# Products h*C shared with GpSimd over seven buffers, the y sum two steps later on TensorE, and u*D put into PSUM first

### What is the reference?

```python
# x: (4, 4096, 1024), D_INNER = 2048, D_STATE = 16
x_and_res = x @ W_in;  xi, res = split(x_and_res)
xi = silu(causal_conv4(xi) + conv_b)                 # u
Bm, Cm = split(xi @ W_xproj)
delta = softplus(xi @ W_dt + b_dt);  A = -exp(A_log)
def step(h, (u_i, d_i, B_i, C_i)):
    h = h * exp(d_i * A) + d_i * B_i * u_i           # 16 states for each channel
    y_i = sum_over_states(h * C_i)
y = (scan(step) + xi * D_param) * silu(res)
x = layernorm(x + y @ W_out)
x = layernorm(x + mixture_of_experts_top2(x))        # the kernel's tail
```

### Which lines change?

In the real half, the products with n = 1, 6 and 11 of each quarter are made by GpSimd, in place, three steps after it has made that step's d*u*B; VectorE makes the other 13. One ring of seven tiles `hb` takes the place of three d*u*B buffers and two product buffers: d*u*B, the state of a GpSimd step (or of any warm step) and the product are in the same tile, which comes free when TensorE has added it. TensorE adds the product of two steps earlier, after the step's dense stage; ScalarE evicts a dense stage one step later. ScalarE writes u*D into `YB` at the start of a quarter and TensorE accumulates onto it, so `combine` is one multiply, now at n = 1. The cast of u to bf16 (`xib`) goes to ScalarE for the warm chunks and stays on GpSimd in two halves for the real ones. silu(u) is done in two halves (steps 13 and 26 in the real half), the delta projections of real chunks are spread over steps 39 to 60, and d turns over six quarter tiles where it had two chunk tiles. The tail takes 8 residual tiles early, before 10.

```diff
-NPRE = 10
+NPRE = 8
-NB = 3
-NY = 2
+NB = 7
+LAG = 3
+LAGY = 2
+NCOMB = 1
+ND = 6
+POOL_N = (1, 6, 11)
+def bc_step(k):
+    return 38 if k + 1 >= PK else 30 + shift(k)
 def dt_step(k, c):
+    if k + 1 >= PK:
+        return 39 + (23 * c) // 16
     return 46 + c if k == 0 else 32 + (29 * c) // 16
+    def buffer_free(e, st):
+        p = st - NB
+        if p >= NR0:
+            e.wait_ge(s_ya, p - NR0 + 1)
+        elif p >= 0:
+            e.wait_ge(s_car, p + 1)
...
 # GpSimd
+        def product(st):
+            r, n = st - NR0, st % NST
+            ge.wait_ge(s_scan, st + 1)
+            ge.wait_ge(s_car, st + 1)
+            ge.tensor_tensor(ct3(hb[st % NB][:]), ct3(hb[st % NB][:]),
+                             bcl[n][:, TA:2 * TA].rearrange("p (o t) -> p o t", o=1)
+                             .broadcast_to([128, QC, TA]), ALU.mult).then_inc(s_yp, 1)
-            if s == 28 + shift(k) and k + 1 < NK:
-                cast_u(k + 1)
+            if PK <= k + 1 < NK and s in (22, 36):
+                cast_u(k + 1, s // 36)
-            if st >= NB:
-                ge.wait_ge(s_scan, st - NB + 1)
-            ge.tensor_tensor(ct3(dBu[st % NB][:])[:, :, 1:TA], ct3(du[q % 2][:])[:, :, 1:TA],
+            buffer_free(ge, st)
+            ge.tensor_tensor(ct3(hb[st % NB][:])[:, :, 1:TA], ct3(du[q % 2][:])[:, :, 1:TA],
...
+            if st - LAG >= NR0 and on_pool(st - LAG - NR0):
+                product(st - LAG)
             if q + 1 < NQ:
-                if n == (11 if k == 0 else 8):
+                if n == (11 if k == 0 else 6):
                     prepare(q + 1)
-                if n == 13:
+                if n == 15:
                     carry_in(q + 1)
...
 # TensorE
+        def sum_y(st):
+            if st < NR0:
+                return
+            r, n = st - NR0, st % NST
+            product_done(te, r)
+            if n == 0:
+                te.wait_ge(s_yd, r // NST + 1)
+            for zb in range(2):
+                mm = te.matmul(YB[:, zb * 512:(zb + 1) * 512], sid128[:],
+                               hb[st % NB][:, zb * 512:(zb + 1) * 512],
+                               start=False, stop=(n == NST - 1), skip_group_check=True)
+            mm.then_inc(s_ya, 1)
         for k in range(-1, NK):
             for s in range(NSTEP):
                 for key in stage_at(k, s):
                     run(key)
-                if k >= 0 and is_real(k):
-                    ... (the same two matmuls on ym, for this step)
+                sum_y(k * NSTEP + s - LAGY)
...
 # ScalarE
-        def silu_u(k):
-            se.wait_ge(s_ev, USE[("cv", k, 7)] + 1)
-            for qd in range(4):
+        def silu_u(k, half):
+            se.wait_ge(s_ev, USE[("cv", k, 4 * half + 3)] + 1)
+            for qd in (2 * half, 2 * half + 1):
                 se.activation(out=quarter(u_b[k % 2], qd), in_=quarter(u_b[k % 2], qd),
                               func=AF.Silu).then_inc(s_u, 1)
+            if not is_real(k):
+                if k >= 1:
+                    se.wait_ge(s_mm, USE[("dt", k - 1, CT - 1)] + 1)
+                for qd in (2 * half, 2 * half + 1):
+                    se.wait_ge(s_u, 4 * k + qd + 1)
+                    se.activation(out=quarter(xib, qd), in_=quarter(u_b[k % 2], qd),
+                                  func=AF.Copy).then_inc(s_xib, 1)
 def decay(st):
             if st >= NR0 + 2:
-                se.wait_ge(s_ym, st - NR0 - 1)
-                se.wait_ge(s_car, st - 1)
+                if on_pool(st - 2 - NR0):
+                    se.wait_ge(s_scan, st - 1)
+                else:
+                    se.wait_ge(s_ym, n_dve(st - 2 - NR0))
+                    se.wait_ge(s_car, st - 1)
+        def seed_y(q):
+            k, qd, r = q // 4, q % 4, q - 4 * PK
+            if r == 0:
+                se.wait_ge(s_scan, max(t for t in range(NR0) if decay_slot(t) == 2) + 1)
+            else:
+                se.wait_ge(s_g, r)
+            for c in range(QC):
+                ct = qd * QC + c
+                ins = se.activation(out=YB[:, c * TA:(c + 1) * TA],
+                                    in_=u_b[k % 2][:, ct * TA:(ct + 1) * TA],
+                                    func=AF.Copy, scale=Dp_c[:, ct:ct + 1])
+            ins.then_inc(s_yd, 1)
         def dense(k, s):
+            if s > 0:
+                for key in stage_at(k, s - 1):
+                    evac(key)
             softplus_at(k, s)
-            for key in stage_at(k, s):
-                evac(key)
             if k + 1 < NK:
-                if s == 26 + shift(k):
-                    silu_u(k + 1)
+                for half in range(2):
+                    if s == (13 if half == 0 and k + 1 >= PK else 26) + shift(k):
+                        silu_u(k + 1, half)
...
 # VectorE
         def combine(q):
             ve.wait_ge(s_ya, NST * (r + 1))
-            for c in range(QC):
-                ... (scalar_tensor_tensor: YB = u * D + YB)
             ve.wait_ge(s_sr, r + 1)
             ve.tensor_tensor(g_b[r % 2][:], YB, quarter(sres, qd), ALU.mult).then_inc(s_g, 1)
-            hout = dec[b] if r >= 0 else h_b[st % 2][:]
-            ve.tensor_tensor_scan(out=hout, data0=dec[b], data1=dBu[st % NB][:], initial=0.0,
+            by_dve = r >= 0 and not on_pool(r)
+            hout = dec[b] if by_dve else hb[st % NB][:]
+            ve.tensor_tensor_scan(out=hout, data0=dec[b], data1=hb[st % NB][:], initial=0.0,
                                   op0=ALU.mult, op1=ALU.add).then_inc(s_scan, 1)
-            if r >= NST and n == 0:
+            if r >= NST and n == NCOMB:
                 combine(q - 1)
-            if r >= 0:
+            if by_dve:
                 ve.wait_ge(s_scan, st + 1)
-                if r >= NY:
-                    ve.wait_ge(s_ya, r - NY + 1)
-                ve.tensor_tensor(ct3(ym[r % NY][:]), ct3(dec[b]),
+                ve.tensor_tensor(ct3(hb[st % NB][:]), ct3(dec[b]),
...
```

More of the change, by code:

```diff
@@ L88, in stage_at @@
             out.append(("cv", k + 1, f // 3))
-        if f == 30:
+        if s == bc_step(k):
             out.append(("bc", k + 1, 0))
@@ L138, with on_pool, n_pool, n_dve @@
 DEPTH = {"x": NX, "cv": NCV, "dt": NDT}
+def on_pool(r):
+    return r % NST in POOL_N
+def n_pool(r):
+    return r // NST * len(POOL_N) + sum(r % NST >= n for n in POOL_N)
+def n_dve(r):
+    return r + 1 - n_pool(r)
 def decay_slot(st):
@@ L204, in build_nc @@
     xib = sf("xib", [128, CT * TA], BF16)
-    d_b = [sf(f"d{i}", [128, CT * TA], F32) for i in range(2)]
+    dring = sf("dring", [128, ND * QW], F32)
     flag_col = sf("flag_col", [128, 1], F32)
@@ L216, in build_nc @@
     du = [sf(f"du{i}", [128, QW], F32) for i in range(2)]
-    dBu = [sf(f"dBu{i}", [128, QW], F32) for i in range(NB)]
-    ym = [sf(f"ym{i}", [128, QW], F32) for i in range(NY)]
-    h_b = ym[0:2]
+    hb = [sf(f"hb{i}", [128, QW], F32) for i in range(NB)]
     bcl = [sf(f"bcl{i}", [128, 2 * TA], F32) for i in range(NST)]
@@ L288, in build_nc @@
     YB = PP[:, 2 * QW:3 * QW]
+    d_of = lambda q: dring[:, (q + 2) % ND * QW:((q + 2) % ND + 1) * QW]
     quarter = lambda buf, qd: buf[:, qd * QW:(qd + 1) * QW]
@@ L310, in build_nc @@
     s_xib = S("s_xib")
+    s_xibr = S("s_xibr")
     s_d = S("s_d")
@@ L327, in build_nc @@
     s_ym = S("s_ym")
+    s_yp = S("s_yp")
+    s_yd = S("s_yd")
+    s_bits = S("s_bits")
     s_ya = S("s_ya")
-    s_cb = S("s_cb")
     s_g = S("s_g")
@@ L342, in build_nc @@
     s_eps = S("s_eps")
-    s_onef = S("s_onef")
     s_bsp = S("s_bsp")
@@ L404, in weights_here, with u_cast, product_done @@
             e.wait_ge(s_w[r][i], 16 * (j // DEPTH[r] + 1 - lead_stores[r][i]))
+    def u_cast(e, k):
+        if is_real(k):
+            e.wait_ge(s_xibr, 4 * (k - PK + 1))
+        else:
+            e.wait_ge(s_xib, 4 * (k + 1))
+    def product_done(e, r):
+        if on_pool(r):
+            e.wait_ge(s_yp, n_pool(r))
+        else:
+            e.wait_ge(s_ym, n_dve(r))
+    def buffer_free(e, st):
[4 more added lines that the diff above has]
+            e.wait_ge(s_car, p + 1)
     def load_g(sy, j):
@@ L428, in cast_weights, with cast_u @@
             ge.dma_start(out=wslot[r][j % dep], in_=wsrc[r][i]).then_inc(s_wc[r][j % dep], 16)
-        def cast_u(k):
-            if k >= 1:
-                ge.wait_ge(s_mm, USE[("dt", k - 1, CT - 1)] + 1)
-            for qd in range(4):
+        def cast_u(k, half):
+            ge.wait_ge(s_mm, USE[("dt", k - 1, CT - 1)] + 1)
+            for qd in (2 * half, 2 * half + 1):
                 ge.wait_ge(s_u, 4 * k + qd + 1)
-                ge.tensor_copy(quarter(xib, qd), quarter(u_b[k % 2], qd)).then_inc(s_xib, 1)
+                ge.tensor_copy(quarter(xib, qd), quarter(u_b[k % 2], qd)).then_inc(s_xibr, 1)
+        def product(st):
[5 more added lines that the diff above has]
+                             .broadcast_to([128, QC, TA]), ALU.mult).then_inc(s_yp, 1)
         def prepare(q):
@@ L443, in prepare @@
                 ge.wait_ge(s_hc, q - 1)
```

(116 more changed lines are left out.)

4 lines of the change are left out of this document (removed).

### Where does the old version spend its time?

How to read it: one execution, slowest core, us unless ns; L and a number is a source line. 1 busy time by engine, 2 the same in 40 slices (tenths; PEclk the granted TensorE clock), 3 DMA queues, 4 the chain that set the end, 5 groups by cost and what they waited for, 6 DMA issues and landing times.

```text
span 4180.7 us, 57142 instructions; the slowest of 8 cores (4144.2 to 4180.7 us)
## 1 busy us (share of the span) xinstructions
PE 2602.5 (62%) x12729; PEld 1469.4 (35%) x12773; DVE 3273.6 (78%) x2187; ACT 2131.3 (51%) x4876; POOL 2779.7 (66%) x1556
## 2 busy tenths in 40 slices
PE   3354444444444467777777878777787765777870
PEld 2243332333323343343444434334443321333430
DVE  1678888888888898878889989898998999552226
ACT  2566666666666665445454555546455444210215
POOL 1889999999999986656667666666766766011003
PEclk7686776767767689999999999999999999988995
DMA  7653545635444346663736537455441312215876
GB/s 160 169 178 113 162 116 170 162 114 167 118 142 129 89 142 116 146 137 82 161 89 166 152 81 170 102 144 141 108 121 58 86 40 94 94 57 188 293 252 239
DMA packets 197736, 569.58 MB, mean 136 GB/s; under 512 B 21624, under 2 KB 87928, under 8 KB 175248
## 3 DMA queue, kind: packets, MB, share of 16 engines
q1 hardware_dynamic: 164736, 433.44, 33.8%
q0 software_dynamic: 32656, 132.36, 15.2%
HBM read 529.25 MB, written 154.14 MB: 163 GB/s over the span
## 4 chain that ended last, share of the span: by engine, by line
DVE 38%; issue 26%; POOL 11%; PE 10%; DMA 8%; ACT 3%; DVEq 1%; another core or an unknown queue 1%; SPq 0%; POOLq 0%; ACTq 0%
DVE PP L944 23%; DVE ym L944 9%; POOL dBu L524 8%; PE PP L1182 3%; DVE ym L954 2%; DMA RA<-wbd 2%; DMA r<-xs 2%; PE PP L1076 2%; PE PP L730 2%; DMA RA<-wbx 1%; PE PP L1133 1%; DVE PP L920 1%; PE PP L712 1%; POOL xib L435 1%; PE PP L682 1%
## 5 line engine op out<-in xcount | busy, mean ns | idle before, releaser
L524 POOL TENSOR_TENSOR dBu<-du,bcl 128x1020 f32<-128x1020 f32 x1024 | 2377.2, 2345 | 450.4 <-DVE PP L944 449.7
L944 DVE TENSOR_TENSOR_SCAN ym<-PP,dBu 128x1024 f32<-128x1024 f32 x512 | 1168.4, 2289 | 288.7 <-POOL dBu L524 266.8
L730 PE MATMUL PP<-ym,sid 128*128 128x512 f32 x2048 | 1046.5, 637 | 492.6 <-DVE ym L954 492.6
L944 DVE TENSOR_TENSOR_SCAN PP<-PP,dBu 128x1024 f32<-128x1024 f32 x512 | 1171.6, 2288 | 64.6 <-POOL dBu L524 52.4
L819 ACT ACTIVATE PP<-d,negA 128x1020 f32<-128x1020 f32 x1024 | 1124.9, 1099 | 2.3 <-issue 1.2
L712 PE MATMUL PP<-xib,RA 128*128 128x256 bf16 x4096 | 575.2, 303 | 315.6 <-ACT d L773 210.2
L954 DVE TENSOR_TENSOR ym<-PP,bcl 128x1024 f32<-128x1024 f32 x512 | 626.8, 1224 | 116.4 <-DVE PP L944 78.7
L730 PEld LDWEIGHTS PP<-ym,sid 128*128 128x128 f32 x2048 | 364.3, 198 | 974.5 <-issue 972.1
L712 PEld LDWEIGHTS PP<-xib,RA 128*128 128x128 bf16 x4096 | 434.4, 108 | 502.3 <-issue 416.8
L831 ACT ACTIVATE carry<-PP 128x4 f32<-128x4 f32 x512 | 88.1, 172 | 857.3 <-DVE ym L954 857.0
L682 PE MATMUL PP<-xb,RA 128*128 128x256 bf16 x3072 | 446.2, 308 | 105.2 <-ACT d L773 37.9
(11 more groups left out here) (153 smaller groups left out, 1839.8 us busy)
## 6 DMA issues: line engine op xcount, KB each, us to landing
RA<-wbd SPq DMA_DIRECT2D x120, 1024.0 KB, 6.6
RA<-wbx SPq DMA_DIRECT2D x184, 512.0 KB, 4.2
bcl<-bc_hbm SPq DMA_DIRECT2D x128, 256.0 KB, 6.5
wre<-Wre POOLq DMA_DIRECT2D x16, 2048.0 KB, 17.4
RA<-wbc SPq DMA_DIRECT2D x120, 256.0 KB, 3.1
ys<-r SPq DMA_DIRECT2D x48, 512.0 KB, 9.2
xs<-g SPq DMA_DIRECT2D x26, 768.0 KB, 7.4
bcl<-bc_hbm SPq DMA_DIRECT2D x128, 128.0 KB, 5.6
```

What stands on the lines that cost most here:

```text
L524: ge.tensor_tensor(ct3(dBu[st % NB][:])[:, :, 1:TA], ct3(du[q % 2][:])[:, :, 1:TA], bcl[n][:, 1:TA].rearrange("p (o t) -> p o t", o=1) .br ...
L730: mm = te.matmul(YB[:, zb * 512:(zb + 1) * 512], sid128[:], ym[r % NY][:, zb * 512:(zb + 1) * 512], start=(n == 0), stop=(n == NST - 1))
L944: ve.tensor_tensor_scan(out=hout, data0=dec[b], data1=dBu[st % NB][:], initial=0.0, op0=ALU.mult, op1=ALU.add).then_inc(s_scan, 1)
```

### How fast was the old version?

| | before |
|---|---|
| time, median of 3 | 4190.38 us (4180.21 to 4202.65) |
| the profiled execution, time / span of its slowest core | 4182.21 / 4180.7 us |
| spans of the eight cores | 4144.2 to 4180.7 us |
| granted TensorE clock, mean of each core | 0.844 to 0.849 |
| busy: VectorE, GpSimd, TensorE, ScalarE | 78%, 66%, 62%, 51% |
| GpSimd busy, 160 to 1400 us (warm half) | 1186.72 of 1240 us |
| VectorE busy, 1440 to 3460 us (real half) | 1826.03 of 2020 us |

### What was predicted before the run?

VectorE was taken to bound the real half and GpSimd the warm half. Savings of 185 us and 55 us from 4190 us gave 3950 us, stated as 3955 us, with a range of 3880 to 4050 us.

### What happened to the run time?

The edit saved 5.1% of the run time.

| | before | after |
|---|---|---|
| time, median | 4193.08 us (4 runs) | 3976.63 us (4 runs, 3967.05 to 3985.93) |
| ratio | 1 | 0.9486, 95% interval 0.9451 to 0.9520 |
| span of the profiled execution's slowest core | 4180.7 us | 3973.6 us |
| granted TensorE clock, mean of each core | 0.844 to 0.849 | 0.825 to 0.831 |

The kernel became 216 us faster; 3955 us were forecast, in a range of 3880 to 4050.

The account below looks back on a forecast made before the run.

Parts of the forecast that it names:

- the 185 forecast: Real half: a quarter costs 57.6 us after the change, 5.8 us less, so 32 quarters save 185 us.
- VectorE sets the pace of the real half: Real half: VectorE bounds it at 63.4 us a quarter, 60.5 us its own work and 2.9 us waits.
- GpSimd, forecast to be busy for 49 us of a quarter: Real half: GpSimd has room for three more products; with preparation and casts its work comes to 49 us a quarter.
- u\*D written by ScalarE: Real half, quarter's end: four u*D operations and the multiply, about 2.9 us on VectorE, become a multiply of some 1.3 us.
- GpSimd bounds the warm half: Warm half: GpSimd takes 1,398 us for 512 steps; moving its 8.3 us cast in eight chunks to ScalarE saves some 55 us.
- VectorE's own work in a quarter: Real half: 13 steps of 3.60 us, 3 of 2.29 us and a multiply of some 1.3 us make 55.0 us.
- The waits, forecast at 2.6 us in a quarter: Real half: VectorE's waits stay near their 2.9 us a quarter, at 2.6 us, though `combine` can wait for a y sum.
- The strongest counter-case: Real half: TensorE and ScalarE set 4.4 us a step, half 2,250 us, kernel some 4,360 us; slower by over 0.5%: 0.04.

### Why was the prediction right?

The forecast was 3955 us and the kernel took 3977; of 235 us expected, 216 came. The causes that it named held. The closeness of the total is in part luck: the real half gave 118 us of the 185 forecast, and gains that were not in the sum covered some of the rest. What it stood on, point by point:

- **VectorE sets the pace of the real half, and three of sixteen products less in each quarter shorten it.** Right, and the largest single part of the measured outcome: with those products put back on VectorE and all else left, the kernel took 4077 us, a ratio to the kernel before of 0.9699 (0.9651 to 0.9747) against 0.9486 for the whole change. That is 89 us of the 216. GpSimd, forecast to be busy for 49 us of a quarter, was so for 48.7 (1,560 us by 32), and made VectorE wait only once in the real half, for 1.1 us.
- **u\*D written by ScalarE takes four operations from VectorE.** Right: put back alone, the kernel took 4042 us, ratio 0.9644 (0.9584 to 0.9703), 66 us by the ratio and 46 us by the real half in the trace.
- **GpSimd bounds the warm half, and the cast of u moved off it saves 55 us.** Right: the warm half went from 1398 to 1338 us, and back to 1394.5 with the cast alone put back, where the kernel took 4031 and 4033 us. The deeper ring of buffers, kept in those runs, gave the warm half 3 us. The number had a gap in its working: 8.3 us in each of eight chunks are 66 us, and the forecast took 55 without a reason. One of the eight casts moved comes before the first scan; seven of 8.3 us are 58 us, near the 60 measured.
- **VectorE's own work in a quarter, forecast at 55.0 us.** It was 53.7 us (1,915 us of the real half without 196 us of waits, by 32). The step with a product takes 3.53 us and not 3.60, the step without one 2.2 us and not 2.29; why the pauses between the two instructions became shorter was not looked into.
- **The waits, forecast at 2.6 us in a quarter.** This is the mis-sized term. The forecast had them stay near what they were; they had been 3.2 us (102 us in all) and became 6.1 us: against the forecast 113 us more over the real half, against 42 us gained on the line above. So the real half gained 118 us where 185 were forecast, or 141 us in the mean of the eight cores. An unforecast 18 us at the start (first scan at 106 us, not 125), 5 us more in the warm half and 10 us behind the last scan made up part of it.

What the waits consist of, by the trace and the runs. First, `combine` for the y sum: 70 us. The forecast named this wait and did not price it by itself. In the stretch read from the trace a burst of silu on ScalarE delays the eviction of a dense stage, TensorE stands without a free PSUM bank for 4.6 us, and the sum, two steps and a dense stage behind, makes `combine` wait 6.5 us. With the sum one step behind, and likewise with the eviction in its own step, this wait fell to 26 us and the scans' waits for ScalarE rose by 31 and 33 us, so little of it was to be had that way. Second, the scans for ScalarE: 125 us. With four large weight transfers for the tail moved out of the real half, these fell to 70 us and the half became 54 us shorter (35 in the mean of the cores); the warm half, which took the transfers, became 57 us longer. The longest of these waits, 23.5 us, followed a load of dense weights, issued while such a transfer ran, for which TensorE stood 25.9 us. The forecast had not looked at transfers at all. Third, the waits grow when VectorE gets faster: with its products back they were 158 us and not 196. That is most of why the three products, 128 us by their durations, gave 84 in the trace.

The strongest counter-case, in which the chain of TensorE and ScalarE sets 4.4 us for every step, did not come: the real half took 59.7 us a quarter, 3.7 us a step with everything in it. That chain shows only in short stretches.

Open: the three undone parts add to about 200 us of the 216 (89 + 66 + 47), but each was undone alone, so the sum is no proof that they are independent. The 18 us at the start came in every run with the rest of the change, also with the cast put back (first scan at 102 us); which part of it gives them was not found. The late eviction has only two runs without it, 3964 and 3940 us, perhaps somewhat faster, so its cost is not shown.

### What carries over to other kernels?

An engine twice as slow at an operation is still the right place for a share of it, if the faster one bounds the stage and the slower one has time: reckon both engines' work for one period, and leave the slower one a margin. Then lower the gain by what the in-order engines behind will give back: here a third of the freed time returned as waits on ScalarE and TensorE. When a transfer is moved out of a stage that it disturbs, the stage that receives it has to be looked at as well: 54 us saved in one half were 57 us lost in the other. And a term for waits deserves its own working: here "near what they were" stood in for 3.2 us a quarter that became 6.1.

### What did the runs show of the hardware?

A stall of TensorE cost more than its length. The windows of TensorE around the stretch shown above, and around the longest stall (window, length, busy us and matmuls, granted clock, DMA share, GB/s):

```profile
2724.00:2733.10 9.10, 9.10 (x49) 1.00 0.38 116
2733.10:2737.70 4.60, 0.04 (x1) 1.00 0.25 57
2737.70:2741.00 3.30, 3.23 (x17) 0.57 0.02 5
2741.00:2749.00 8.00, 8.00 (x36) 0.96 0.50 142
```

```profile
1521.00:1533.00 12.00, 12.00 (x56) 0.92 1.23 132
1533.00:1559.00 26.00, 0.18 (x1) 0.57 0.87 132
1559.00:1563.00 4.00, 3.94 (x17) 0.50 0.49 198
1563.00:1575.00 12.00, 12.00 (x34) 0.96 0.21 66
```

After 4.6 us without work the granted clock was 0.57, mostly the lower level of 1.2 GHz, and the stage of 16 matmuls took 3.22 us where it takes 1.91 at the full 2.4 GHz; after 26 us it was 0.50 and 3.57 us. So the wait that began at ScalarE was lengthened by 1.3 us on its way to VectorE. Over the real half the granted clock was 0.90, with 0.95 before. The Trainium skill, "TensorE: Matmul & The Clock Gate", section "Part 1: The HAM clock gate", has it that the array falls to half its clock once idle; these rows agree, with 0.50 after the 26 us.

A 512 KB load of dense weights, 4.2 us from issue to landing in the median of the whole kernel, took 32.6 us in the median of the four issued in the 50 us after the 4 MB cast of W_out was issued:

```profile
RA<-wbx SPq DMA_DIRECT2D x4, 512.0 KB, 32.6
```

GpSimd's added work did not slow VectorE's products, which read one operand from PSUM and one from SBUF: they took 1225 ns, against 1224 before, and GpSimd's d\*u\*B 2347 ns against 2345.
